# A dense graph built eight chunks of edges at a time in two halves, and transfers of 125 partitions issued as 112 and 13

### Which function is being tuned?

```python
def setup_inputs(seed=0):
    ...
    src = jnp.concatenate([_s, _d, _loop])
    dst = jnp.concatenate([_d, _s, _loop])
    ...

def _gcn(x, W, b, row, col, ew):
    x = x @ W
    n = x.shape[0]
    deg = jax.ops.segment_sum(ew, col, num_segments=n) + 1.0
    dinv = jax.lax.rsqrt(deg)
    norm = dinv[row] * ew * dinv[col]
    agg = jax.ops.segment_sum(norm[:, None] * x[row], col, num_segments=n)
    return agg + (dinv * dinv)[:, None] * x + b
...
def _switch_moe_block(x, ln_w, w_router, wi, wo):
    ...
    next_states = jnp.where(routed[..., None], combined.astype(x.dtype), normed)
    ...
    return x + router_prob * next_states
...
def gat_layer(x, W, a_src, a_dst, bias, src, dst, heads, out_c, concat):
    ...
    e = jax.nn.leaky_relu(al_s[src] + al_d[dst], NEG_SLOPE)
    m = jax.ops.segment_max(e, dst, num_segments=n)
    ...
```

### What does the change do?

Two things are done. First the loop of the dense graph takes eight chunks a turn, as two halves of four whose code stands twice, each with its own part of A and G (G now lies in `low["spare"]`, a part of a large buffer that is free here). `edge` is laid out with its five numbers in rows, so that the scalars of four chunks lie next to each other. VectorE no longer works chunk by chunk with a scalar for each partition; it makes a half's four one-hots in one operation of two operands (L392, 512 elements), its G in one (L394, 1000), and parts 0 and 1 in two (L398, 512 each). The second operand is `mine` or `key` in 16 bits, each value stored twice in a row and broadcast in pairs. POOL fetches these for each half (L316 and L318) and makes nothing else. ACT makes part 2 of all chunks (L501). The keys are no longer lowered by the window's start; instead VectorE adds WIN to `key_iota` behind each window (L404), after waiting for its own last operation, and waits for that (`moved`) before it goes on. TensorE waits once a half instead of once a chunk, and the closing matmul has 2 columns instead of 512.

Second, transfers with 125 partitions at eight places are issued as one of 112 and one of 13, and their semaphores are waited for at 32 instead of 16.

The diff, without most of the lines that it takes out (they stand in the functions above):

```diff
...
+ROWS = ((0, 112), (112, 125))
+LANDED = 16 * len(ROWS)
...
-                    dve.wait_ge(src_in[t // 2], 16)
+                    dve.wait_ge(src_in[t // 2], LANDED)
...
-    GR = 4
+    HALF_GR, GR = 4, 8
...
-        edge = sb("edge", [EPC, NC_E + GR, 5])
+        edge = sb("edge", [EPC, 5, NC_E + GR])
         wrest = sb("wrest", [EPC, NC_E])
-        mine = sb("mine", [EPC, GR, 5])
-        key = sb("key", [EPC, GR])
-        act_edges, pool_edges = sb("act_edges", [EPC, GR, 5]), sb("pool_edges", [EPC, GR, 5])
+        mine = sb("mine", [EPC, 2, 3, HALF_GR, 2], BF16)
+        key = sb("key", [EPC, 2, HALF_GR, 2], I16)
+        act_edges = sb("act_edges", [EPC, GR])
...
-        A = sb("A", [EPC, GR, 4, 128], BF16)
-        G = sb("G", [EPC, GR, T * WIN], BF16)
+        A = sb("A", [EPC, 2, 4, HALF_GR, 128], BF16)
+        G = low["spare"][:EPC, 0:GR * T * WIN // 2].bitcast(BF16).rearrange("p (r g n) -> p r g n", r=2, g=HALF_GR)
...
+        def each_window(eng, w, begun, work):
+            first, end = limits(eng, w)
+            with eng.Fori(first, end, GR) as ch:
+                work(ch, count(eng, begun))
+                eng.reg_add(begun, begun, 1)
+        def pairs(x):
+            return x.rearrange("p g (m two) -> p g m two", two=2)
+        def pair_for_all(x, m):
+            return x.unsqueeze(2).broadcast_to([EPC, HALF_GR, m, 2])
+        def for_each_chunk(x, m):
+            return x.rearrange("p (m two) -> p m two", two=2).unsqueeze(1).broadcast_to([EPC, HALF_GR, m, 2])
...
+            pool.sem_inc(hot_dve, 2)
             begun = counter(pool, "begun_pool")
+            def fetch(ch, at):
+                for h in range(2):
+                    chunks = bass.ds(ch + h * HALF_GR, HALF_GR)
+                    pool.wait_ge(hot_dve, at * 2 + (h + 1))
+                    nc.gpsimd.tensor_copy(mine[:, h, :, :, :],
+                                          edge[:, 0:3, chunks].unsqueeze(3).broadcast_to([EPC, 3, HALF_GR, 2])).then_inc(copied, 1)
+                    nc.gpsimd.tensor_copy(key[:, h, :, :],
+                                          edge[:, 4, chunks].unsqueeze(2).broadcast_to([EPC, HALF_GR, 2])).then_inc(copied, 1)
             with pool.Fori(0, NWIN) as w:
...
-            dve.sem_inc(hot_dve, 1)
             begun = counter(dve, "begun_dve")
+            def one_hots(ch, at):
+                for h in range(2):
+                    dve.wait_ge(copied, at * 4 + (2 * h + 2))
+                    dve.wait_ge(used, at * 2 + (h + 1))
+                    one = pairs(A[:, h, 3, :, :])
+                    nc.vector.tensor_tensor(one, for_each_chunk(lo_iota[:], 64), pair_for_all(mine[:, h, 0], 64),
+                                            ALU.is_equal).then_inc(hot_one, 1)
+                    nc.vector.tensor_tensor(pairs(G[:, h, :, :]), for_each_chunk(key_iota[:].rearrange("p a w -> p (a w)"), T * WIN // 2),
+                                            pair_for_all(key[:, h], T * WIN // 2), ALU.is_equal)
+                    dve.wait_ge(hot_one, at * 2 + (h + 1))
+                    for p in range(2):
+                        last = nc.vector.tensor_tensor(pairs(A[:, h, p, :, :]), one, pair_for_all(mine[:, h, 1 + p], 64), ALU.mult)
+                    last.then_inc(hot_dve, 1)
             with dve.Fori(0, NWIN) as w:
...
+                each_window(dve, w, begun, one_hots)
+                dve.wait_ge(hot_dve, count(dve, begun) * 2 + 2)
+                nc.vector.tensor_scalar(key_iota[:], key_iota[:], float(WIN), None, ALU.add).then_inc(moved, 1)
+                dve.wait_ge(moved, w + 1)
...
+            def windows(bank):
+                sums = ps[:, bank, :]
+                def accumulate(ch, at):
+                    for h in range(2):
+                        pe.wait_ge(hot_dve, at * 2 + (h + 3))
+                        pe.wait_ge(hot_act, at * 2 + (h + 2))
+                        for g in range(HALF_GR):
+                            for i in range(4):
+                                off = 256 * (i == 3)
+                                last = nc.tensor.matmul(sums[:, off:off + T * WIN], A[:, h, i, g, :], G[:, h, g, :],
+                                                        start=False, stop=True, skip_group_check=True)
+                        last.then_inc(used, 1)
+                return accumulate
             with pe.Fori(0, NWIN // 2) as w2:
                 for half in range(2):
                     w = w2 * 2 + half
...
                     pe.wait_ge(win_out, w + 1)
...
+                    nc.tensor.matmul(ps[:, 5 + half, :], zero_b[:, 0:128], zero_b[:], start=True, stop=True)
+                    each_window(pe, w, begun, windows(5 + half))
+                    nc.tensor.matmul(ps[:, 5 + half, 0:2], zero_b[:, 0:128], zero_b[:, 0:2], start=False, stop=True,
+                                     skip_group_check=True).then_inc(win_done, 1)
...
+            def last_part(ch, at):
+                act.wait_ge(hot_act, at * 2 + 1)
+                nc.scalar.activation(act_edges[:], edge[:, 3, bass.ds(ch, GR)], ACT.Copy).then_inc(copied_act, 1)
+                act.wait_ge(copied_act, at + 1)
+                for h in range(2):
+                    act.wait_ge(hot_one, at * 2 + (h + 1))
+                    for g in range(HALF_GR):
+                        n = h * HALF_GR + g
+                        last = nc.scalar.activation(A[:, h, 2, g, :], A[:, h, 3, g, :], ACT.Copy, scale=act_edges[:, n:n + 1])
+                    last.then_inc(hot_act, 1)
+            def last_parts(w):
+                each_window(act, w, begun, last_part)
...
-                    sp.dma_start(copy.rearrange("(t p) d -> p t d", p=NT)[:, t:t + 2, :], XN[:, t:t + 2, :]).then_inc(stored, 16)
-            sp.wait_ge(stored, 16 * T)
+                    for p0, p1 in ROWS:
+                        sp.dma_start(copy.rearrange("(t p) d -> p t d", p=NT)[p0:p1, t:t + 2, :], XN[p0:p1, t:t + 2, :]).then_inc(stored, 16)
+            sp.wait_ge(stored, LANDED * T)
...
-            eng.dma_start(XN[:, t, :], eo[t * NT:(t + 1) * NT, :]).then_inc(bl[t], 16)
+            for p0, p1 in ROWS:
+                eng.dma_start(XN[p0:p1, t, :], eo[t * NT + p0:t * NT + p1, :]).then_inc(bl[t], 16)
...
+    for p0, p1 in ROWS:
+        sp.dma_start(rows["srow"][p0:p1, h % SRING, :], ald[h:h + 1, :].rearrange("a n -> (a n)").partition_broadcast(p1 - p0)).then_inc(
+            rows["s_ld"][h % SRING], 16)
...
-                sp.dma_start(out[t * NT:(t + 1) * NT, :], X[:, t, :]).then_inc(stored, 16)
-            sp.wait_ge(stored, 16 * T)
+                for p0, p1 in ROWS:
+                    sp.dma_start(out[t * NT + p0:t * NT + p1, :], X[p0:p1, t, :]).then_inc(stored, 16)
+            sp.wait_ge(stored, LANDED * T)
...
-                                sp.dma_start(X[:, 2 * i:2 * i + 2, :],
-                                             ins["x"].rearrange("(t p) d -> p t d", p=NT)[:, 2 * i:2 * i + 2, :]).then_inc(x_in[i], 16)
+                                for p0, p1 in ROWS:
+                                    sp.dma_start(X[p0:p1, 2 * i:2 * i + 2, :],
+                                                 ins["x"].rearrange("(t p) d -> p t d", p=NT)[p0:p1, 2 * i:2 * i + 2, :]).then_inc(x_in[i], 16)
...
```

More of the change, by code:

```diff
@@ L288, in _ @@
             pool.wait_ge(lims, 1)
[L289 removed]
+            pool.sem_inc(hot_dve, 2)
             begun = counter(pool, "begun_pool")
[L291 to L302 removed]
+            def fetch(ch, at):
[6 more added lines that the diff above has]
+                                          edge[:, 4, chunks].unsqueeze(2).broadcast_to([EPC, HALF_GR, 2])).then_inc(copied, 1)
+            with pool.Fori(0, NWIN) as w:
+                each_window(pool, w, begun, fetch)
         @block.vector
@@ L469, in _ @@
             begun = counter(act, "begun_act")
-            def second_parts(w):
-                first, end = limits(act, w)
-                with act.Fori(first, end, GR) as ch:
-                    at = count(act, begun)
-                    act.wait_ge(hot_act, at + 1)
-                    nc.scalar.activation(act_edges[:, :, 2:5], edge[:, bass.ds(ch, GR), 2:5], ACT.Copy).then_inc(copied_act, GR)
-                    act.wait_ge(copied_act, at + GR)
-                    for g in range(GR):
-                        act.wait_ge(hot_one, at + (g + 1))
-                        for part in (0,) * (g == BY_ACT) + (1, 2)[:1 + g % 2]:
-                            last = nc.scalar.activation(A[:, g, part, :], A[:, g, 3, :], ACT.Copy,
-                                                        scale=act_edges[:, g, part + 2:part + 3])
-                        last.then_inc(hot_act, 1)
-                    act.reg_add(begun, begun, GR)
+            def last_part(ch, at):
[10 more added lines that the diff above has]
+                each_window(act, w, begun, last_part)
             def copy_out(w, bank):
@@ L1390, in leaky @@
                 if s == 0:
```

(4 more changed lines are left out.)

108 lines of the change are left out of this document (30 added, 78 removed).

### What does the profiler show before the change?

The page is one execution under the profiler, slowest core; times in us unless marked ns, Lnnn a source line. Parts: engine busy times, 40 slices in busy tenths (PEclk is TensorE's granted clock), DMA queues, the critical chain, the costliest instruction groups (busy, mean ns, idle before and its releaser), DMA issues. The chain is left out here.

```text
span 1924.9 us, 28160 instructions
## 1 busy us (share of the span) xinstructions
PE 1525.6 (79%) x8595; PEld 1123.4 (58%) x8596; DVE 1127.9 (59%) x2715; ACT 626.1 (33%) x1575; POOL 352.5 (18%) x428
## 2 busy tenths in 40 slices
PE   3788888889935761696188887999987999999997
PEld 2344444576534320453187776455545888888886
DVE  3788988835572102599999997342123654254254
ACT  2599999500020100410155555130002222122122
POOL 0366666330020110000000000300004510310300
PEclk9899999989955896798599998999998999999998
DMA  4000000100153893222012201100002100100111
GB/s 137 1 0 0 0 0 0 41 0 27 64 201 121 316 392 135 70 61 78 0 39 42 53 27 50 22 26 1 0 1 66 36 17 1 50 17 1 33 41 41
DMA packets 77402, 106.31 MB, mean 55 GB/s; under 512 B 31676, under 2 KB 56377, under 8 KB 76195
## 3 DMA queue, kind: packets, MB, share of 16 engines
q1 hardware_dynamic: 75389, 96.97, 15.7%
q0 software_dynamic: 1280, 6.29, 0.9%
q10 hardware_dynamic: 650, 1.92, 0.3%
HBM read 90.33 MB, written 14.85 MB: 55 GB/s over the span
## 5 line engine op out<-in xcount | busy, mean ns | idle before, releaser
L1357 PE MATMUL ps<-B,gat_room 125*125 125x97 f32 x1600 | 195.1, 278 | 88.8 <-DVE gat_room L1317 88.8
L1357 PEld LDWEIGHTS ps<-B,gat_room 125*125 125x125 f32 x1600 | 182.3, 190 | 102.0 <-DVE gat_room L1317 99.6
L446 PE MATMUL ps<-g_G,g_A 125*128 125x250 bf16 x1600 | 212.3, 271 | 26.1 <-ACT g_A L481 9.3
L481 ACT ACTIVATE g_A<-g_A,g_act_edges 125x128 bf16<-125x128 bf16 x700 | 224.1, 390 | 9.6 <-DVE g_A L378 3.8
L446 PEld LDWEIGHTS ps<-g_G,g_A 125*128 125x128 bf16 x1600 | 132.5, 97 | 107.1 <-issue 56.1
L300 POOL TENSOR_SCALAR g_A<-g_lo_iota,g_pool_edges 125x128 bf16<-125x128 int16 x200 | 171.1, 858 | 70.8 <-PE ps L446 63.4
L1312 ACT ACTIVATE gat_room<-gat_room,g_scol 125x1250 f32<-125x1250 f32 x80 | 106.9, 1338 | 102.9 <-DVE gat_room L1306 102.9
L1122 DVE CUSTOM_DVE_ANT_0 g_junk<-g_srow,MN 125x1250 bf16<-125x1250 f32 x90 | 131.5, 1461 | 9.1 <-DMA g_srow<-ald 6.2
L1306 DVE SCALAR_TENSOR_TENSOR gat_room<-g_ab,g_scol 125x1250 f32<-125x1250 f32 x80 | 121.1, 1514 | 2.0 <-PE ps L1357 1.6
L1317 DVE SCALAR_TENSOR_TENSOR gat_room<-gat_room,CT 125x1250 f32<-125x1250 f32 x80 | 116.7, 1459 | 1.4 <-ACT gat_room L1312 1.3
L380 DVE TENSOR_SCALAR g_G<-g_key_iota,g_key 125x250 bf16<-125x250 int16 x400 | 115.5, 289 | 0.0
(11 more groups left out here) (343 smaller groups left out, 3073.1 us busy)
## 6 DMA issues: line engine op xcount, KB each, us to landing
expert_w<-in_L_ffn_wi_dram SPq DMA_DIRECT2D x16, 1152.0 KB, 13.2
expert_w<-in_L_ffn_wo_dram SPq DMA_DIRECT2D x16, 1152.0 KB, 13.9
g_ab<-abd SPq DMA_DIRECT2D x9, 1220.7 KB
g_srow<-ald SPq DMA_DIRECT2D x9, 610.4 KB
c_fold_w<-in_L_gnn_W_dram SPq DMA_DIRECT2D x12, 384.0 KB, 4.7
gat_room<-in_L_gnn_W_dram SPq DMA_DIRECT2D x4, 1152.0 KB, 6.5
a_raw<-in_L_ffn_Wqk_dram SPq DMA_DIRECT2D x12, 384.0 KB, 3.5
X<-in_x_dram SPq DMA_DIRECT2D x5, 750.0 KB
```

The source lines that it names most:

```text
L446: last = nc.tensor.matmul(sums[:, off:off + T * WIN], A[:, g, i, :], G[:, g, :], start=False, stop=False, skip_group_check=True)
L481: last = nc.scalar.activation(A[:, g, part, :], A[:, g, 3, :], ACT.Copy, scale=act_edges[:, g, part + 2:part + 3])
L1357: last = nc.tensor.matmul(ps[:NT, bank, at:at + C + 1], P[:, i % PR, t * NT:(t + 1) * NT], hx[:, s, h, :], start=(s == 0 and t % GO == 0), ...
```

### What were the times without the change?

| what | us |
|---|---|
| median of three runs | 1927.92 |
| lowest and highest of them | 1922.19, 1930.46 |
| the profiled execution | 1926.13 |
| its span | 1924.9 |
| busy: PE, DVE, ACT, POOL | 1525.6, 1127.9, 626.1, 352.5 |

### What was expected?

It took ACT, VectorE and TensorE, feeding one another, to bound the dense loop, and 125-partition transfers to hold up other stages. Six terms, 90.6 us off the profiled 1926.1, gave 1835.5, plus 1.8 to the median: 1837, range 1812 to 1880.

### Faster or slower?

Change in run time: -4.8%.

The changed kernel takes 1834.57 us, the median of four runs (1817.45 to 1840.86); the kernel before took 1928.03 (four runs). The ratio is 0.9515, 95% interval [0.9452, 0.9577]. The prediction was 1837, the range 1812 to 1880.

A forecast was written before the change was run, and what follows sets the result against it.

The forecast's parts named there:

- Loop: Dense graph's loop: a window every 5.1 us instead of 5.94, 259 us for 297, so -38.
- Input: Input's norm: pairs of tiles arrive at 390 GB/s, the norm ends at about 22.8 instead of 39.6, -16.5 us.
- Load-back: Load-back of the experts' results: 2.0 us a pair at 390 GB/s instead of 6.15, -21 us.
- Routing: End of routing: at 390 GB/s the stores are hidden and the stage ends with VectorE, -9.6 us.
- End: SP's last wait, for the output stores: 7.5 us falls to about 3.5, -4.
- Rows of the attention: Attention: one wait of 2.3 us for `g_srow` mostly goes, -1.5; the wide layer's wait for `g_ab` counts at nothing.
- (a): Rival: the loop's two-source operations run at 1.04 ns an element, loop +95 us, about 1970 in all; chance 0.10.
- (b): Rival: the split does nothing for the transfers, only the loop's -38 is left, 1890 us; chance 0.06.
- (c): Rival: the loop stays at its period, only the transfers win, 1875 us; chance 0.06.
- (d): Rival: TensorE's clock falls, matmuls cost 7.3 us a window, loop +73, about 1948 us in all; chance 0.02.

The follow-up runs named there:

- e4_step_late: The changed kernel with two copies of key_iota, the copy of the window before stepped behind this window's operations; 1780.92 us, ratio 0.9271.
- the split alone: The changed kernel with the dense graph's loop of before, so only the split transfers are new; 1880.3 us, ratio 0.978 to the kernel before.
- the loop alone: The changed kernel with every 125-partition transfer in one piece again, so only the loop is new; 1879.94 us, ratio 0.9769 to the kernel before.

### Why was the prediction right, point by point?

**Loop: -38 forecast, -45.4 measured** (297.1 to 251.7). The price of 0.52 ns, half of the two-source slope of the earlier trace rows, held to a few ns: 421 and 674 ns for 0.42 and 0.675. The chain after the wait, 1.40 from the earlier trace rows, was 1.42. The period was 4.97 where I had 5.1, which makes 6.5 of the 7.4 us; the wait for the own result and the semaphore took next to nothing of the 0.15 that I gave them. `e4_step_late` confirms the chain by covering it again, and shows that TensorE needs at most 3.87 us a window, not 4.5 to 4.8: I took busy time over count, 212.3/1600 = 0.133 us, from a stream that waits break up, and in the changed kernel, where 32 matmuls follow one another, the same count is busy for 181.7 us.

**Input: -16.5 forecast (39.6 - 22.8 would be 16.8), -11.6 measured. Load-back: -21 forecast, -14.9** (-12.1 in the load-back and -2.8 to its first pair). One term was mis-sized in both, the speed of the split transfers: 390 GB/s was read from a stream on 128 partitions, and 112 and 13 rows get 227. The mechanism, that 125 rows leave two thirds of the engines idle, was right: their share rose from about a third to 0.98. With 128 rows both forecasts nearly come true: the norm ends at 22.9, and the load-back wins 20.1 us (26.6 - 11.1, and 11.57 - 6.94 ahead of its first pair).

**Routing: -9.6 forecast.** The end of the stores: 25.0 to 14.6 us from VectorE's end to the experts, -10.4, right. In the profiled execution another -16.0 came from the clock. The prediction had treated VectorE's part as fixed and did not see that the stores had covered TensorE's clock; it named a clock at 0.50 in that stage and drew no conclusion for it. In runs with the low clock throughout this is 0. That the median stayed beside the forecast is in part luck: six of the nine times on record lie near it and three some 18 us below, still within the range.

**End: -4 forecast.** SP's last wait fell from 7.5 to 2.0 us, and the time from VectorE's last combination to the end from 10.0 to 5.4: -4.7.

```profile
SPq L1600 <- DMA out_dram<-X: 2.0, 1, 2.0
```

**Rows of the attention: -1.5 forecast, -2.4 measured** (129.2 to 126.8 from the last eviction of the first layer's projection to the end of that block). The wide layer won nothing, as forecast: its wait for `g_ab` is still 19.7 us of 20.4, beside the projection.

The sum without routing's clock: 45.4 + 11.6 + 14.9 + 10.4 + 4.7 + 2.4 = 89.4 for 90.6 forecast. Two misses, -7 and +11, met: the agreement of the total is better than that of its terms, and that is luck too. Of the remaining 19 us in the profiled execution 16 are the clock; some 6 lie in and ahead of the attention experts, where profiles of kernels that do not differ there are as far apart, and 2 went back ahead of the first projection.

**Rivals.** (a) is real, but needs the pattern without pairs. (b) is refuted by the split alone. (c) is refuted by the loop alone. (d) did not come about in the loop, whose clock stayed at 0.99 to 1.00; a clock did decide 16 us elsewhere. The 7.3 us a window of (d) has no row in the prediction; twice the 3.60 us of 32 matmuls at 1.00 would be 7.2.

### What carries over to other kernels?

Price an operation that no row shows by the ratio of rows that differ in one thing (width, sources), and then look at what a new wait uncovers: the chain of branch, load and registers behind it cost 1.42 us a window, more than the 0.97 that the change gained there, and stepping a copy one window late gave 1.10 back. For transfers, count the rows and look at the engines' share: 125 rows used a third of it here, 112 and 13 all of it but at 227 of the 390 GB/s, and reading three rows too many, 128, came to 369. When a stage's last wait is taken away, ask what it had covered, the clock too.

### What did the runs show of the hardware?

- With all 16 DMA engines busy, 3 KB rows moved at 227 GB/s in pieces of 112 and 13, and in pieces of 128 at 369. A packet of 3072 bytes took 205 ns on average in the first case, 133 in the second and 126 among the experts' weights.
- A two-source 16-bit operation took 0.52 ns an element with scalars stored twice and 1.04 with a stride of 0 in the innermost place.
- In routing TensorE's granted clock stayed at 0.50 in seven of twelve profiles (before the change through 25 us in which TensorE was busy without a break, 562.3 to 587.3), was at 1.00 from about 5 us on in three, and rose and fell again in two. With matmuls ahead of it one of five runs took 1819 us and four 1831 to 1838.
- POOL's fetch of `key` takes 0.64 us beside VectorE's operations and 0.19 when VectorE pauses:

```profile
171.23 0.64 POOL L318 CAST g_key<-g_edge 125x8 int16 x1
172.65 0.20 POOL L316 CAST g_mine<-g_edge 125x24 bf16 x1 [0.79 <-DVE g_A L398]
172.79 0.19 POOL L318 CAST g_key<-g_edge 125x8 int16 x1
```
